# A conditioned transformer block on eight cores: which DMA queue carries the weights, and which PSUM banks the score rounds use

### What is the reference?

```python
# per core: x (1024, 576), c (576,); heads H = 16, DH = 36
ada = silu(c) @ ada_w + ada_b
shift_msa, scale_msa, gate_msa, shift_mlp, scale_mlp, gate_mlp = split(ada, 6)

def attention(x):                       # over the heads of one token, not over tokens
    qkv = (x @ qkv_w + qkv_b).reshape(n, t, 3, H, DH)
    attn = softmax(einsum('nthd,ntkd->nthk', q * DH ** -0.5, k))
    out = einsum('nthk,ntkd->nthd', attn, v)
    out = out.transpose(0, 2, 1, 3).reshape(n, t, d)
    return out @ proj_w + proj_b

x = x + gate_msa * attention(modulate(layernorm(x), shift_msa, scale_msa))
x = x + gate_mlp * mlp(modulate(layernorm(x), shift_mlp, scale_mlp))   # 576 -> 2304, GELU, -> 576
```

### What was edited?

Four things are changed. (1) Queues: SyncE loads the first two x tiles and the first third of qkv_w, waits for the first ada weights, and loads the rest of qkv_w; after that its queue carries only the q/k/v exchange, the masks, the residual tiles and the output. The other x tiles and all 32 jobs are issued by GpSimd, jobs 1 to 14 at one per two slots (job j at slot 2(j - 1)). (2) Jobs are taken at one per two slots from slot 6 to slot 48 (jobs 0 to 2 in slots 6 to 8), so several ada and proj jobs come later; the G turns move from slot 16 to slot 23. (3) The proj jobs are staged in rooms A1 to A3 in place of G0 to G2. (4) The first 16 score rounds use PSUM bank 3 alone, so each waits for the exponentials of the one before it; turns may use bank 4 beside bank 7 up to two slots ahead of the first M.

```diff
--- before.py
+++ after.py
@@ -53,8 +53,9 @@
 
 ROUNDS_FROM = 17
 NORM_FROM = (None, 5, 12, 26)
-SPARE_BANKS = (7, 3, 4)
-ROOMS = ("S0 S1 A0 A1 A2 A3 A4 S0 S1 A0 " "G0 G1 G2 " "S0 S1 S0 S1 S0 S1 S0 S1 S0 S1 " "S0 S1 R0 R1 R2 S0 S1 S0 S1").split()
+X_LOADS = {1: 4, 3: 5, 5: 6, 7: 7}
+SPARE_BANKS = (7, 4, 3)
+ROOMS = ("S0 S1 A0 A1 A2 A3 A4 S0 S1 A0 " "A1 A2 A3 " "S0 S1 S0 S1 S0 S1 S0 S1 S0 S1 " "S0 S1 R0 R1 R2 S0 S1 S0 S1").split()
 
 EVACUATED = {"U": "u", "V": "v", "P": "p", "M": "m", "D": "d"}
 
@@ -105,7 +106,8 @@
             last_use["W"] = n
         else:
             quiet = not any(k in s_at or k - 1 in t_at for k in range(n - 1, n + 4))
-            bank = min(SPARE_BANKS if quiet else SPARE_BANKS[:1], key=lambda k: last_use.get(k, -9))
+            spare = SPARE_BANKS[:3 if quiet else 2 if n < first_m[0] - 2 else 1]
+            bank = min(spare, key=lambda k: last_use.get(k, -9))
             if n - last_use.get(bank, -9) < 2 and not must:
                 return
             last_use[bank], last_use[step], turn_banks[step, a, b] = n, n, bank
@@ -119,7 +121,7 @@
     def job(j, n):
         put(("J", j, 0))
         later = [i for i in range(j + 1, JOBS) if ROOMS[i] == ROOMS[j]]
-        if later:
+        if later and later[0] >= W1_FIRST + 2:
             loads.setdefault(n + 1, []).append(later[0])
 
     turn_banks.update({("L", 0, k): SPARE_BANKS[k] for k in range(3)})
@@ -128,11 +130,10 @@
     put(("le", 0, 0), ("le", 0, 1), ("le", 0, 2))
 
     splits = {0: [(1, 0), (1, 1)], 1: [(1, 2), (1, 3)], 2: [(1, 4)], 3: [(2, 0)], 4: [(2, 1)], 5: [(2, 2)], 6: [(2, 3)], 7: [(2, 4)]}
-    job_slots = {5: (0,), 6: (1,), 7: (5,), 8: (2,), 9: (6,), 10: (3,), 11: (7,), 12: (4,), 13: (8,), 14: (9,), 17: (10,), 19: (11,), 21: (12,),
-                 27: (13,), 29: (14,), 31: (15,), 33: (16,), 36: (17,), 38: (18,), 41: (19,), 43: (20,), 46: (21,), 48: (22,)}
-    job_slots[first_m[0]] = (23,)
-    job_slots.update({first_m[0] + 1 + k: (24 + k,) for k in range(JOBS - 24)})
-    loads[6] = [j for j in range(JOBS) if ROOMS[j][0] == "G"]
+    job_slots = {6: (0,), 7: (1,), 8: (2,), 10: (3,), 12: (4,), 14: (5,), 16: (6,), 18: (7,), 20: (8,), 22: (9,), 24: (10,), 26: (11,), 28: (12,)}
+    job_slots.update({30 + 2 * k: (W1_FIRST + k,) for k in range(W1_JOBS)})
+    job_slots.update({first_m[0] + k: (W2_FIRST + k,) for k in range(W2_JOBS)})
+    loads.update({2 * (j - 1): [j] for j in range(1, W1_FIRST + 2)})
     loads[first_m[0] + 1] = [j for j in range(JOBS) if ROOMS[j][0] == "R"]
     for n, unit in enumerate(main):
         if unit[0] == "U" and unit[2] == 0:
@@ -150,6 +151,8 @@
             put(("te", t_at[n], 0))
         for j in loads.get(n, ()):
             put(("l", j, 0))
+        if n in X_LOADS:
+            put(("x", X_LOADS[n], 0))
         if n in s_at:
             g = s_at[n]
             put(("E", g, 0))
@@ -176,7 +179,7 @@
                 last_use["W"] = n
         for j in job_slots.get(n, ()):
             job(j, n)
-        if n == 16:
+        if n == 23:
             turns += [("G", k, 0) for k in range(3)]
         if n < 3 * 13 and n % 13 == 11:
             moves += [(n, ("q", n // 13, k)) for k in range(6)]
@@ -211,7 +214,7 @@
     MSA = 2 * D
     BP = 96
     BN = 7 * D // BP + 2 * HEADS
-    F_BANKS, SLOTS = 3, 6
+    F_BANKS, SLOTS, SINGLE_S = 3, 6, 4 * GT
     BANK_S, BANK_T, BANK_O, BANK_L = 3, 5, 6, 7
     IDENTITY_SET, ROWS_CLEAR, CONSTANTS = 4, 10, 22
     assert REM == 64 and -(-D // P) == KC and T == NT * P and D == TB * DH and MLP == 2 * JOB and MF == 2 * PAIRS and 2 * D == QK_TILES * P
@@ -385,14 +388,17 @@
         def turn_bank(at):
             return turn_banks[at]
 
-        before_turn, before_round, in_bank, rounds_so_far = {}, {}, {}, 0
+        def round_bank(g):
+            return BANK_S + g % 2 if g >= SINGLE_S else BANK_S
+
+        before_turn, before_round, in_bank, rounds_in = {}, {}, {}, {}
         for at in order:
             if at in turn_banks and at[0] in "LGXN":
-                before_turn[at] = (in_bank.get(turn_bank(at), 0), rounds_so_far if turn_bank(at) != BANK_L else 0)
+                before_turn[at] = (in_bank.get(turn_bank(at), 0), rounds_in.get(turn_bank(at), 0))
                 in_bank[turn_bank(at)] = turn_at[at] + 1
             if at[0] == "S":
-                before_round[at[1]] = in_bank.get(BANK_S + at[1] % 2, 0)
-                rounds_so_far = at[1] + 1
+                before_round[at[1]] = in_bank.get(round_bank(at[1]), 0)
+                rounds_in[round_bank(at[1])] = at[1] + 1
 
         units = [at for at in order if at[0] in "UVPM" or (at[0] == "D" and at[2] == 0)]
         fill_at = {at: n for n, at in enumerate(units)}
@@ -427,6 +433,9 @@
         x_rows = x[0].rearrange("(p i) d -> p i d", i=NT)
         out_rows = out[0].rearrange("(p i) d -> p i d", i=NT)
         block = ctx.enter_context(nc.Block())
+
+        def load_x(engine, t):
+            engine.dma_start(tok[:, x_slot(t), :], x_tiles[t // TQ, t % TQ]).then_inc(x_in[t], 16)
 
         def load_job(engine, j):
             earlier = [i for i in range(j) if ROOMS[i] == ROOMS[j]]
@@ -449,24 +458,17 @@
             sp.dma_start(cond_c[:, 0:KF], cond[:, 0:KF * P].rearrange("a (c p) -> p (a c)", p=P), allow_slow_non_contiguous=True).then_inc(cond_in, 16)
             sp.dma_start(cond_c[0:REM, KF:KC], cond[:, KF * P:D].rearrange("a p -> p a"), allow_slow_non_contiguous=True).then_inc(cond_in, 16)
 
-            def load_x(t):
-                sp.dma_start(tok[:, x_slot(t), :], x_tiles[t // TQ, t % TQ]).then_inc(x_in[t], 16)
-
             for t in range(TQ):
-                load_x(t)
+                load_x(sp, t)
             for n, cols in enumerate(WQ_PARTS):
+                if n == 1:
+                    sp.wait_ge(ada_in[KF], 32)
                 for c in range(KF):
                     sp.dma_start(wq_stage[:, c, cols], qkv_w[c * P:(c + 1) * P, cols]).then_inc(wq_in[n][c], 16)
                 for r in (slice(0, REM), slice(REM, P)):
                     sp.dma_start(wq_stage[r, KF, cols], qkv_w[KF * P:D, cols]).then_inc(wq_in[n][KF], 16)
-            for t in range(TQ, 3 * TQ):
-                load_x(t)
-
             def load_residual(t):
                 sp.dma_start(tok[:, x1_slot(t), :], x_rows[:, t, :]).then_inc(xres_in[t], 16)
-
-            for j in range(7):
-                load_job(sp, j)
 
             def load_masks(c):
                 for k in range(2):
@@ -511,10 +513,7 @@
                                  v_dram[c, b * R + i * TB:b * R + (i + 1) * TB].rearrange("t h c -> h t c")).then_inc(v_loaded[a], 16)
                 if step == "le" and b == 2:
                     sp.wait_ge(turn_mm, turn_at["L", a, 2] + 1)
-                    if a == 0:
-                        load_x(6)
-                        load_x(7)
-                    else:
+                    if a:
                         load_residual(2 * a - 2)
                         load_residual(2 * a - 1)
                 if step == "d" and a % 2:
@@ -589,6 +588,10 @@
             bias_to(0, wq_l[:, KF, WQ_PARTS[2]], REM, qkv_bias_in)
             bias_to(1, wp_l[:, KF, :], REM, proj_bias_in)
             bias_to(2, bias_rows, 0, fc2_bias_in)
+            pool.wait_ge(ada_in[KF], 32)
+            for t in range(TQ, 2 * TQ):
+                load_x(pool, t)
+            load_job(pool, 0)
             constant(pool.memset(xa_b[REM:P, :], 0.0))
             constant(pool.memset(xa_b[REM:REM + 2, :], 1.0))
             constant(pool.memset(mask[:, 0, :], 0.0))
@@ -619,6 +622,10 @@
                     bias_to(3, w1_l[:, KF, :], REM, fc1_bias_in)
                 if step == "l":
                     load_job(pool, a)
+                if step == "x":
+                    if a >= 3 * TQ:
+                        pool.wait_ge(turn_mm, turn_at["L", 0, 2] + 1)
+                    load_x(pool, a)
                 if step == "J" and a in POOL_LOWS:
                     h, l, rows = jobs[a][1]
                     pool.wait_ge(job_high, high_count[a])
@@ -721,7 +728,7 @@
                         act.wait_ge(t_mm, a - 1)
                     for k in range(4):
                         at = slice(k * P, (k + 1) * P)
-                        last = act.activation(probs[:, a % 2, at], ps[:, BANK_S + a % 2, at], ACT.Exp, bias=shift[:, a % 2, k:k + 1],
+                        last = act.activation(probs[:, a % 2, at], ps[:, round_bank(a), at], ACT.Exp, bias=shift[:, a % 2, k:k + 1],
                                               scale=SCALE / QSCALE ** 2)
                     last.then_inc(exp_done, 1)
                 if step == "te":
@@ -873,7 +880,7 @@
                     dve.wait_ge(s_mm, a + 1)
                     if a >= 2:
                         dve.wait_ge(shift_done, a - 1)
-                    dve.tensor_reduce(negmax[:, a % 2, :], ps[:, BANK_S + a % 2, :].rearrange("p (k c) -> p k c", k=4), AX.X, ALU.max,
```

(7 more changed lines are left out.)

### What does the profiler show before the change?

The page is one execution under the profiler, slowest core; times in us unless marked ns, Lnnn a source line. Parts: engine busy times, 40 slices in busy tenths (PEclk is TensorE's granted clock), DMA queues, the critical chain, the costliest instruction groups (busy, mean ns, idle before and its releaser), DMA issues.

```text
span 543.5 us, 10424 instructions; the slowest of 8 cores (528.2 to 543.5 us)
## 1 busy us (share of the span) xinstructions
PE 433.6 (80%) x3680; PEld 356.1 (66%) x3680; DVE 265.4 (49%) x519; ACT 195.3 (36%) x431; POOL 100.9 (19%) x118
## 2 busy tenths in 40 slices
PE   0005747719999889787978988999988999999997
PEld 0005535516878768566857766987766888888875
DVE  0064829725645665464986653344653343424311
ACT  1051546316446464554435451314451311211100
POOL 5062006600024334444810000000000000000000
PEclk9999978667768777679989998999998999999999
DMA  7967626983364368536411034200000000010000
GB/s 174 220 174 198 182 84 173 228 211 90 76 164 107 108 143 253 121 115 181 147 44 45 1 70 128 66 1 2 2 23 1 24 2 1 1 45 1 2 23 22
DMA packets 42006, 49.65 MB, mean 91 GB/s; under 512 B 20850, under 2 KB 30594, under 8 KB 41092
## 3 DMA queue, kind: packets, MB, share of 16 engines
q1 hardware_dynamic: 37170, 32.13, 23.2%
q0 software_dynamic: 4128, 14.21, 9.2%
q10 hardware_dynamic: 658, 2.66, 1.8%
HBM read 39.26 MB, written 9.44 MB: 90 GB/s over the span
## 4 chain that ended last, share of the span: by engine, by line
PE 53%; DMA 14%; DVE 12%; issue 9%; ACT 9%; SPq 2%; POOL 1%; DVEq 0%; ACTq 0%; POOLq 0%
PE ps L1124 18%; PE ps L1139 16%; DMA qk_by_features<-qk_out 6%; PE ps L1107 5%; DMA tok<-x 5%; PE ps L1044 3%; DMA shared<-qk_by_features 3%; PE ps L1036 3%; ACT probs L724 2%; PE ps L954 2%; PE ps L948 1%; DVE negmax L876 1%; PE ps L1070 1%; ACT ln_h L647 1%; DVE shared L930 1%
## 5 line engine op out<-in xcount | busy, mean ns | idle before, releaser
L1139 PE MATMUL ps<-w_q,shared 128*128 128x288 f16 x864 | 114.7, 291 | 0.0
L1139 PEld LDWEIGHTS ps<-w_q,shared 128*128 128x128 f16 x864 | 85.7, 100 | 21.8
L1036 PE MATMUL ps<-ln_h,w_q 128*128 128x256 f16 x324 | 52.3, 319 | 15.8 <-DVE qk_out L857 6.9
L1124 PE MATMUL ps<-ln_h,w_h 128*128 128x256 f16 x360 | 51.8, 275 | 5.8 <-DVE v_out L869 2.9
L1036 PEld LDWEIGHTS ps<-ln_h,w_q 128*128 128x128 f16 x324 | 36.4, 114 | 26.0 <-issue 17.5
L557 POOL TENSOR_TENSOR rstd<-mv,epsilon 128x2 f32<-128x2 f32 x8 | 2.0, 249 | 266.3 <-DVE mv L767 266.2
L755 ACT ACTIVATE gelu<-ps 128x512 f32<-128x512 f32 x36 | 21.4, 594 | 67.5 <-PE ps L1124 59.7
L948 PE MATMUL ps<-ones,w_h 128*128 128x1 f32 x40 | 8.3, 332 | 45.6 <-DVE w_h L806 45.6
L1124 PE MATMUL ps<-ln_l,w_h 128*128 128x256 f16 x288 | 43.7, 275 | 0.0
L1124 PE MATMUL ps<-ln_h,w_l 128*128 128x256 f16 x288 | 43.7, 275 | 0.0
L1124 PEld LDWEIGHTS ps<-ln_h,w_h 128*128 128x128 f16 x360 | 35.3, 99 | 11.2 <-issue 6.8
(11 more groups left out here) (170 smaller groups left out, 800.2 us busy)
## 6 DMA issues: line engine op xcount, KB each, us to landing
stage<-L_cond_fc_w POOLq DMA_DIRECT2D x14, 576.0 KB, 5.7
shared<-qk_by_features SPq DMA_DIRECT2D x24, 288.0 KB
tok<-x SPq DMA_DIRECT2D x16, 288.0 KB, 5.5
qk_by_features<-qk_out SPq DMA_DIRECT2D x36, 128.0 KB, 3.0
shared<-L_cond_qkv_w SPq DMA_DIRECT2D x12, 288.0 KB, 17.1
w_l<-L_cond_ada_w ACTq DMA_DIRECT2D x4, 576.0 KB, 10.8
w_l<-L_cond_ada_w SPq DMA_DIRECT2D x4, 576.0 KB, 18.9
v_by_heads<-v_out SPq DMA_DIRECT2D x8, 288.0 KB, 5.6
```

The costliest lines, as they stand in the source:

```text
L1036: last = pe.matmul(ps[:, fill_bank(step, a, b), 0:QT], wa[:, b * P:(b + 1) * P], xa, start=(i == 0), stop=(i == PASSES - 1))
L1124: last = pe.matmul(ps[:, fill_bank(step, a, b), u * QT:(u + 1) * QT], wa[:, m * P:(m + 1) * P], xa, start=(i == 0), stop=(i == PASSES - 1))
L1139: last = pe.matmul(ps[:, bank, 0:HALF], ga[:, m, u * P:(u + 1) * P], wa[:, m, cols], start=(m == 0 and i == 0), stop=False)
```

### How fast was the old version?

| | before |
|---|---|
| time, median of 3 runs | 540.99 us (540.33 to 541.89) |
| profiled execution: time, span of its slowest core | 545.03 us, 543.5 us |
| spans of the 8 cores | 528.2 to 543.5 us |
| mean granted TensorE clock of the cores | 0.903 to 0.961 |
| busy: TensorE matmul, VectorE, ScalarE, GpSimd | 80%, 49%, 36%, 19% |
| bytes moved by one core | 49.65 MB, of which 32.13 on SyncE's queue q1 and 14.21 on GpSimd's q0 |

### What was predicted before the run?

The prediction took TensorE to be fed late by the exchange through DRAM on SyncE's queue. Waits 13 us, smaller idle 1 and clock 3, less 3 given back, saved 14 us: 527 us, between 514 and 541.

### Did it help?

Change in run time: +0.84%.

| | before | after |
|---|---|---|
| time, median of 8 runs each | 540.56 us (538.27 to 541.89) | 544.89 us (542.63 to 546.48) |
| ratio after / before, 95% interval | | 1.0084 [1.0062, 1.0105] |
| spans of the 8 cores | 528.2 to 543.5 us | 532.5 to 544.7 us |
| mean granted clock of the cores | 0.903 to 0.961 | 0.943 to 0.958 |
| busy: TensorE, VectorE, ScalarE, GpSimd | 80%, 49%, 36%, 19% | 76%, 48%, 36%, 20% |

A forecast was written before the change was run, and what follows sets the result against it.

The forecast's parts named there:

- the sum: The prediction's total ahead of the MLP: 17 us gained less 3 us given back, so 14 us saved.
- conversion work among the score rounds: Weight conversions moved behind slot 16 into the score rounds, on ScalarE and VectorE: 3 us lost, single-bank waiting included.
- the first stores: TensorE's 6.9 us wait for the output buffer behind q/k stores on SyncE's queue: 1 us was to stay.
- fewer stops lift the clock: From 60 to 120 us, 37.4 us of TensorE work at 0.9 instead of about 0.78: 3 us counted.
- The reads of chunk 0: TensorE's 11.1 us wait for six reads ahead of the first score round: 4 us was to stay.
- One weight load per two slots: Loads expected to share the 16 engines with the six reads, part of why 4 of 11.1 us would stay.
- The named rival: Rounds, transposes and conversions as one serial ScalarE/VectorE loop, 0.5 us longer in each of 16 rounds: 545 us; slower 0.12.
- everything behind the attention of the first chunks is passed on: The MLP, TensorE's own work, was to pass on the whole 14 us saved ahead of it.

### Why was the prediction wrong?

The prediction was 527 us, faster by 14 us, within 514 to 541; measured are 544.9 us, slower by 0.84%.

**The main cause is a wait that the change left behind.** SyncE issues the masks and the read-back of chunk 1 only after the three proj weights are split. That wait protected the memory in which these weights were staged; the change stages them elsewhere, keeps the wait, and moves the proj jobs to slots 24, 26 and 28, onto the slots in which SyncE comes to it. SyncE then stands 16.6 us, and since it takes its steps in order, the stores of the next U slots stand behind it. The first of them is issued at 162.04 us and takes 10.80 us behind six reads; until it lands no output buffer is free, and TensorE waits 13.0 us. With this one wait deleted the kernel took 530.2 us, 1.7% faster than before in place of 0.8% slower. Moving the three jobs alone, in the old kernel, made that one 2.8% slower.

**The step that failed is one that the sum did not have.** The prediction counted the later jobs only as conversion work among the score rounds, on ScalarE and VectorE, within 3 us for this and the single bank. It did not ask who waits for a job's end, and where that waiter stands in its engine's order; that stood at nothing in the sum and is 14.7 us, from 544.9 to 530.2 us. The diff showed both the new slots and the rooms A1 to A3, and the listing showed the wait in step q. Without it the kernel gained 9.1 us (530.2 beside 539.3 us), where the prediction had 14.

**What the emptied queue gives was forecast rightly for the first stores, and half of it is lost again at later ones.** The prediction said that 6 of the 6.9 us that TensorE waits behind the first stores go and that fewer stops lift the clock. That wait, 6.6 us on core 3 before, is gone after; but weight loads issued from 70.88 us on then meet later stores of the same kind, one of which takes 10.29 us, and TensorE waits 4.2 us for the output buffer at the V matmuls, where it was 0.3 us before. Of the 6 us, 2 to 3 are kept on this core. The first store of q/k lands 2.0 us after its issue in place of 13.1 (means of the cores), and the store of the fourth U slot leaves 8.0 us earlier (67.4 in place of 75.4 us). On core 3 the granted clock from 60 to 80 us is 1.00 in place of 0.83, with 143 matmuls in place of 91. From 60 to 120 us, weighted by TensorE's busy time in the windows of this core, it is about 0.90 in place of 0.82, near what the prediction had; from 100 to 120 us alone it is lower than before, 0.57 in place of 0.67. Before, seven weight jobs were still arriving on the same queue up to 66.60 us, with two x tiles issued behind them, when the first store was issued at 59.94 us; after, what had been loading had landed by 58.00 us, before the store was issued at 61.20 us. No run tells the part of the queue from that of the fewer loads in flight.

**The reads of chunk 0 were mis-sized, and put down to the wrong queue.** The prediction said that SyncE's queue still holds weights when the six reads of q and k ahead of the first score round are issued, and that with it emptied 7 of the 11.1 us of TensorE's wait for them go. They do not: on core 3 it is 12.4 us before and 14.6 us after. In the kernel before, the last of that queue's weight jobs had landed at 66.60 us on core 3, and the reads were issued from 100.70 us; the weights beside them came on GpSimd's queue, before and after. From the first read's issue to the first score matmul it is 20.5 us before and 21.0 us after (means; the 16.23 us that the prediction took for six reads are those of the last one). "One weight load per two slots" is an order in a list, not a pace: GpSimd waits only for its staging rooms and its own work, and issues jobs 7 to 12 within 8 us (93.45 to 100.93 us on core 3), on top of the reads, and the DMA engines are 0.97 busy from 100 to 120 us. By the Trainium skill ("DMA: Bandwidth & Descriptors", section "Issuing engines are not separate DMA queues") DMAs from different engines run on the same 16 DMA engines and interleave, and another issuing engine saves only the time to initiate them. The trace agrees, with the DMA engines 0.97 busy and the wait at 14.6 us in place of 12.4.

The reads are issued 10.2 us earlier (89.3 in place of 99.5 us, means) and the first score matmul starts 9.7 us earlier (110.3 in place of 120.0), yet the max of round 0 only 6.9 us earlier. The missing 2.8 us are the store of a U slot behind the reads: on core 3 it takes 20.97 us, ScalarE waits 16.8 us for its buffer in place of 11.2, and the max stands behind what ScalarE then does. With all weight loads but the first held back until the reads had landed, the reads' wait was 8.2 us in place of 11.4 and that store took 12.4 us in place of 18.1, but the wait for v grew from 1.1 to 7.5 us, and the kernel was 0.7% slower.

**The named rival was not the mechanism.** The prediction put the other side down to the serial loop of rounds over ScalarE and VectorE, at 545 us. The time came out there by chance, for another reason: with the proj wait kept and two score banks back the kernel took 545.9 us, though TensorE's waits for the exponentials fell from 9.0 to 3.5 us. With the proj wait gone, the kernel with the single bank was the faster one, 530.2 us against 533.0 us. The longer rounds that the rival named are there all the same: without the proj wait, rounds 0 to 15 take 107.0 us on one bank and 101.4 us on two (106.1 us before the change). But from round 15 to the first GELU it is 17.8 us in place of 26.9 (23.1 before the change), where the turns may use a second bank. The sum had no term for this.

**That everything behind the attention of the first chunks is passed on was right.** From the first GELU to the end, before and after take 285.5 and 285.6 us, means of the cores.

What stays open is how the 15.7 us between 539.3 and 555.0 us, in the old kernel with the proj jobs moved, divide between SyncE's wait and the later proj matmuls, and whether it is the turns' second bank that shortens the way from round 15 to the first GELU.

### What carries over to other kernels?

When a step is moved to another slot or its buffer elsewhere, list every wait on its semaphore, on all engines, the queue-issuing one above all: a wait whose reason has gone costs nothing until its producer moves, and then it holds all that stands behind it in order. A list that puts one load in every second slot paces nothing unless the issuing engine waits for something in these slots. A queue of its own does not free a transfer from what shares the DMA engines with it. And where the first instruction that a large read feeds comes earlier, look also at the small store issued behind that read: its buffer can be what the next step waits for.

### What did the runs show of the hardware?

A wait on SyncE in front of a few DMA issues stops all its later issues, though they need none of what it waits for: 16.6 us there became a 13.0 us hole on TensorE. The Trainium skill ("DMA: Bandwidth & Descriptors", section "Anatomy of one DMA — SWDGE (gpsimd) path") says that DMA engines do not wait on semaphores and that the wait happens on the issuing sequencer before dispatch; the chain agrees, with the masks issued 0.07 us after the split ended (155.40 + 0.75 to 156.22 us).

A store of 128 KB lands in 2.9 us (median of 36 after, core 3); issued right behind six reads of 288 KB it takes 10.80 and 20.97 us, the second of these with weight jobs in flight too. The reads of one chunk, 1.7 MB, took 17.1 us from the first issue to the issue that waited for their landing, with a single weight load of 576 KB, a store of v (288 KB) and two U stores beside them, longer than I had estimated for reads nearly alone (10 to 13 us).
